# Two columns per VectorE operation: fetching node columns by bitwise AND and XOR in a two-layer graph network

## The edit

VectorE fetches three tiles a turn in both layers (groups 2, 4 and 6), where it fetched two (3 and 5). ScalarE fetches two in layer 0 (3 and 5, before 4 and 6) and one in layer 1 (5, before 6). VectorE takes two columns in one operation on 32-bit words: the first column is a per-partition scalar, ANDed with the pair (-1, 0), and the result is XORed with the second column in both places; this leaves (first XOR second, second). When all 64 pairs of a tile are there, one operation XORs the second of each pair into the first, which gives the first column back. It waits for the last pair by a semaphore of VectorE's own.

```diff
-VEC_PICKED = ({3: (0, 0, 0, 1, 1, 1, 2, 2), 5: (2, 3, 3, 3, 3, 4, 4, 4)},
-              {3: (0, 0, 0, 1, 1, 1, 2, 2), 5: (2, 3, 3, 3, 3, 4, 4, 4)})
-ACT_PICKED = ({4: (0, 0, 0, 1, 1, 1, 2, 2), 6: (2, 3, 3, 3, 4, 4, 4, 5)},
-              {6: (0, 0, 1, 1, 2, 2, 3, 3)})
+VEC_PICKED = ({2: (0, 0, 0, 0, 1, 1, 1, 1), 4: (2, 2, 2, 2, 3, 3, 3, 3), 6: (4, 4, 4, 4, 5, 5, 5, 5)},
+              {2: (0, 0, 0, 0, 1, 1, 1, 1), 4: (2, 2, 2, 2, 3, 3, 3, 3), 6: (4, 4, 4, 4, 5, 5, 5, 5)})
+ACT_PICKED = ({3: (0, 0, 0, 1, 1, 1, 2, 2), 5: (2, 3, 3, 3, 3, 4, 4, 4)},
+              {5: (0, 0, 1, 1, 2, 2, 3, 3)})
...
-                    for e, col in zip(edges_of, cols):
-                        ins = copy(turned[:, SLOTS[u], e:e + 1], col)
-                    if c + 1 == len(steps):
-                        ins.then_inc(picked[u], 1)
+                    fetch(layer, m, u, edges_of, cols)
...
+            pool.iota(first_only[:], pattern=[[1, 2]], base=-1, channel_multiplier=0).then_inc(ident_made, 1)
...
+            def fetch(layer, m, u, edges_of, cols):
+
+                first_alone = first_only[D:2 * D] if layer == 0 else first_only[0:D]
+                for e, one, two in zip(edges_of[::2], cols[::2], cols[1::2]):
+                    ins = dve.scalar_tensor_tensor(out=turned_bits[:, SLOTS[u], e:e + 2], in0=first_alone,
+                                                   scalar=one.bitcast(I32), in1=two.bitcast(I32).to_broadcast([D, 2]),
+                                                   op0=ALU.bitwise_and, op1=ALU.bitwise_xor)
+                if edges_of[-1] + 1 == P:
+
+                    ins.then_inc(pairs_made[u], 1)
+                    pairs = turned_bits[:, SLOTS[u], :].rearrange("d (e o) -> d e o", o=2)
+                    dve.wait_ge(pairs_made[u], m)
+                    carry_wait(dve)
+                    dve.tensor_tensor(pairs[:, :, 0], pairs[:, :, 0], pairs[:, :, 1], ALU.bitwise_xor
+                                      ).then_inc(picked[u], 1)
...
-                    pick_columns(dve, dve.tensor_copy, VEC_PICKED, 0, t, u)
+                    pick_columns(dve, fetch, VEC_PICKED, 0, t, m, u)
...
-                    pick_columns(dve, dve.tensor_copy, VEC_PICKED, 1, t, u)
+                    pick_columns(dve, fetch, VEC_PICKED, 1, t, m, u)
```

More of the change, by code:

```diff
@@ L129, in build @@
         turned = sb("turned", [D, PICKS, P])
+        turned_bits = turned.ap().bitcast(I32)
+        first_only = sb("first_only", [P, 2], I32)
         idx = sb("idx", [P, RING, TILES], I32)
@@ L204, in build @@
         attr_up = ring_sem("attr_up")
-        picked_up = ring_sem("picked_up")
+        picked_up = {u: sem(f"picked_up{u}") for u in SLOTS}
         ew_in = ring_sem("ew_in")
@@ L212, in build @@
         B_spread = ring_sem("B_spread")
-        picked = ring_sem("picked")
+        picked = {u: sem(f"picked{u}") for u in SLOTS}
+        pairs_made = {u: sem(f"pairs_made{u}") for u in sorted({*VEC_PICKED[0], *VEC_PICKED[1]})}
         res_in = sem("res_in")
@@ L285, in window_start, with pick_columns @@
             return eng.snap(start, min_val=0, max_val=N_PAD)
-        def pick_columns(eng, copy, picked_here, layer, t, step):
+        def pick_columns(eng, fetch, picked_here, layer, t, m, step):
             for u, steps in picked_here[layer].items():
@@ L403, in _ @@
             pool.iota(lane_i[:], pattern=[[0, 1]], base=0, channel_multiplier=1).then_inc(ident_made, 1)
-            pool.wait_ge(ident_made, 3)
+            pool.iota(first_only[:], pattern=[[1, 2]], base=-1, channel_multiplier=0).then_inc(ident_made, 1)
+            pool.wait_ge(ident_made, 4)
             pool.affine_select(out=ident[:], in_=ident[:], compare_op=ALU.not_equal, fill=1.0, base=0,
@@ L495, in load_next_batch @@
                               ).then_inc(res_in, 16)
-            def copy_column(out, col):
-                return act.activation(out, col, ACT.Copy)
+            def fetch(layer, m, u, edges_of, cols):
+                for e, col in zip(edges_of, cols):
+                    ins = act.activation(turned[:, SLOTS[u], e:e + 1], col, ACT.Copy)
+                if edges_of[-1] + 1 == P:
+                    ins.then_inc(picked[u], 1)
             def turn0(k, t, m, own):
@@ L502, in turn0 @@
                     relu(m, u)
-                    pick_columns(act, copy_column, ACT_PICKED, 0, t, u)
+                    pick_columns(act, fetch, ACT_PICKED, 0, t, m, u)
             def batch0(s, c, m):
@@ L548, in turn1 @@
                     relu(m, u)
-                    pick_columns(act, copy_column, ACT_PICKED, 1, t, u)
+                    pick_columns(act, fetch, ACT_PICKED, 1, t, m, u)
             def window_on(k):
@@ L572, in _ @@
             first_credit(pe, seg_done, B_spread)
-            pe.wait_ge(ident_made, 4)
+            pe.wait_ge(ident_made, 5)
             pe.wait_ge(dve_setup, 3)
@@ L710, in _ @@
             dve.tensor_reduce(high_g[:], dst_rows, AX.X, ALU.max).then_inc(dve_setup, 1)
-            dve.wait_ge(ident_made, 4)
+            dve.wait_ge(ident_made, 5)
             dve.wait_ge(dve_setup, 2)
```

## What the kernel has to compute

```python
def gnn0(x):                       # layer 0
    msg = relu(x[src] + edge_attr)                    # 200000 x 64
    agg = segment_sum(msg, dst)                       # 12500 x 64
    return relu(((1 + eps) * x + agg) @ W.T + b)
def gnn1(h):                       # layer 1
    m = relu(concat([h[src], h[dst], e]) @ W1 + b1) @ W2 + b2
    return segment_sum(m, dst)
x = layernorm(x + gnn0(x))
x = layernorm(x + gnn1(x))
```

## Baseline

| what | value |
|---|---|
| median of 3 runs | 3741.77 us (3739.46 to 3742.13) |
| profiled execution, its time | 3740.85 us |
| profiled execution, its span | 3739.0 us |
| GpSimd busy | 2768.2 us, 74%, 2940 instructions |
| TensorE busy (matmul) | 2288.2 us, 61% |
| ScalarE busy | 1916.1 us, 51% |
| VectorE busy | 1840.3 us, 49%, 16430 instructions |
| chain that ended last | POOL 65%, issue 24%, DVE 4%, PE 3% |

### Profiler output for the unedited kernel

How to read it: one execution, slowest core, us unless ns; L and a number is a source line. 1 busy time by engine, 2 the same in 40 slices (tenths; PEclk the granted TensorE clock), 3 DMA queues, 4 the chain that set the end, 5 groups by cost and what they waited for, 6 DMA issues and landing times.

```text
span 3739.0 us, 72987 instructions
## 1 busy us (share of the span) xinstructions
PE 2288.2 (61%) x11195; PEld 1914.9 (51%) x11196; DVE 1840.3 (49%) x16430; ACT 1916.1 (51%) x11738; POOL 2768.2 (74%) x2940
## 2 busy tenths in 40 slices
PE   3565556566556555565565666665766766665666
PEld 2443444444444444344365656665666656665565
DVE  5454545454455545455444444444544444454454
ACT  4454545464555546455454545544644555464554
POOL 7777777777777777777477777777777777777775
PEclk8665666566666666666556656556655666666666
DMA  4222222222222222222122222322322222222322
GB/s 118 66 62 60 63 65 63 61 64 66 63 62 63 65 63 62 63 66 63 43 77 70 77 72 73 82 69 73 82 73 77 77 73 77 73 82 64 82 77 56
DMA packets 237463, 260.61 MB, mean 70 GB/s; under 512 B 134348, under 2 KB 145580, under 8 KB 236944
## 3 DMA queue, kind: packets, MB, share of 16 engines
q1 hardware_dynamic: 129400, 135.75, 12.4%
q0 software_dynamic: 93824, 96.26, 11.8%
q10 hardware_dynamic: 13784, 24.83, 2.1%
HBM read 243.66 MB, written 12.93 MB: 69 GB/s over the span
## 4 chain that ended last, share of the span: by engine, by line
POOL 65%; issue 24%; DVE 4%; PE 3%; DVEq 2%; ACT 1%; POOLq 1%; DMA 0%; ACTq 0%; SPq 0%
POOL gat L415 65%; DVE turned L302 2%; PE sum_ps L591 1%; DVEq L295 1%; PE z_ps L670 1%; DVEq L300 1%; PE z_ps L603 1%; POOLq L312 0%; PE wide_ps L644 0%; DVEq L334 0%; DVE x_b L823 0%; DVE gat L832 0%; PE z_ps L613 0%; DVE hot L773 0%; PE z_ps L623 0%
## 5 line engine op out<-in xcount | busy, mean ns | idle before, releaser
L415 POOL DMA_INDIRECT gat<-A_dram,idx x1480 | 1396.5, 944 | 491.8 <-issue 491.8
L415 POOL DMA_INDIRECT gat<-in_x,idx x1452 | 1370.8, 944 | 448.7 <-issue 442.3
L591 PE MATMUL sum_ps<-hot,msg 128*64 128x96 f32 (+1 forms) x6272 | 1014.3, 348 | 580.3 <-ACT msg L483 574.4
L302 DVE COPY turned<-nodes 64x1 f32 x14336 | 969.4, 149 | 716.4 <-issue 712.1
L591 PEld LDWEIGHTS sum_ps<-hot,msg 128*64 128x64 f32 (+1 forms) x6272 | 921.9, 214 | 677.5 <-ACT msg L483 667.4
L498 ACT ACTIVATE turned<-nodes 64x1 f32 x10752 | 1058.5, 186 | 342.1 <-issue 339.8
L670 PE MATMUL z_ps<-B_win,attr 97*128 97x64 f32 x3136 | 646.2, 394 | 435.5 <-ACT attr L540 435.4
L670 PEld LDWEIGHTS z_ps<-B_win,attr 97*128 97x128 f32 x3136 | 615.7, 302 | 472.9 <-ACT attr L540 259.3
L483 ACT ACTIVATE msg<-gat 128x512 f32<-128x512 f32 x392 | 246.2, 628 | 708.1 <-DVE gat L835 518.2
L773 DVE TENSOR_TENSOR hot<-dst_rel,wide_ps 128x768 f32<-128x768 f32 x392 | 367.5, 943 | 301.3 <-issue 301.3
L832 DVE TENSOR_TENSOR gat<-z_ps,gat 128x512 f32<-128x512 f32 x392 | 256.2, 653 | 488.9 <-PE z_ps L623 161.7
(11 more groups left out here) (83 smaller groups left out, 775.0 us busy)
## 6 DMA issues: line engine op xcount, KB each, us to landing
attr<-in_dst_row SPq DMA_DIRECT2D x196, 384.0 KB
attr<-in_ea SPq DMA_DIRECT2D x196, 256.0 KB
gat<-A_dram,idx POOLq DMA_INDIRECT x1480
gat<-in_x,idx POOLq DMA_INDIRECT x1452
idx<-in_src SPq DMA_DIRECT2D x395, 4.0 KB
B_win<-B_dram SPq DMA_DIRECT2D x196, 24.0 KB
x_b<-in_x ACTq DMA_DIRECT2D x15, 224.0 KB, 2.8
x_b<-x_dram ACTq DMA_DIRECT2D x15, 224.0 KB, 2.9
```

The lines of the kernel that those rows point to most:

```text
L302: ins = copy(turned[:, SLOTS[u], e:e + 1], col)
L415: pool.indirect_dma_start(out=gat[:, u, j * D:(j + 1) * D], out_offset=None, in_=table[:, :], in_offset=bass.IndirectOffsetOnAxis(ap=idx[: ...
L591: mm = pe.matmul(sum_ps[u % 2][0:rows, 0:WIN], msg[:, u, j, 0:rows], hot[:, u, j, :], start=(j == 0), stop=(j == TILES - 1))
```

## Expected

The prediction took GpSimd as the bound before and VectorE's longer turn as the cost after: +98 us in layer 0 and -20 us in layer 1, together 3820 us, between 3675 and 4040.

## Measured

New time over old: 1.1422, so slower.

| what | before | after |
|---|---|---|
| median | 3741.69 us (4 runs) | 4273.67 us (4271.48 to 4274.35, 4 runs) |
| ratio | | 1.1422, 95% interval 1.1402 to 1.1442 |
| span of the profiled execution | 3739.0 us | 4272.5 us |
| GpSimd busy | 2768.2 us, 74% | 2716.8 us, 64% |
| VectorE busy | 1840.3 us, 49% | 2485.5 us, 58% |

The account below looks back on a forecast made before the run.

Parts of the forecast that it names:

- 1.25 us a gather: GpSimd's gathers follow one another every 1.25 us; 56 fewer would save 70 us if GpSimd stays the bound.
- some 5 us to spare: In two turns of layer 0, VectorE stood waiting for a gather for only 4.80 us.
- The price of a pointer: VectorE's pair operations read a column through a scalar pointer, about 0.05 us each; an operation was estimated at 0.12 us.
- The join: On VectorE, each of three tiles a turn ends in a joining operation, estimated at 0.35 us.
- The trip over TensorE: Each of VectorE's three tiles a turn also ends in a trip over PE that cost 0.88 us before.
- slower operations hide a part of the address work: VectorE's chunk: 0.96 us of operations, gap 0.55 us; 33 us a turn, 4.5 us more than before.
- 7 was forecast: Layer 0: two turns go from 130 to 137 us, 3.5 us a turn more, +98 us in all.
- the 0.7 us: Layer 1 was to end some 0.7 us a turn shorter, -20 us in all.
- 3.9 us of waits: In layer 1 VectorE waited for gathers 108.1 us over 28 turns, 3.9 us a turn.
- The rival: Pointer free, address work hidden behind operations: VectorE keeps up with 51 gathers a turn, 3672 us; faster had chance 0.34.

## Afterwards

### Why the prediction was wrong

**The main cause.** VectorE fetches columns in chunks of 16, and for each chunk it first puts 16 column addresses into registers; an operation that takes a pair of columns needs as many addresses as two copies did. This address work, and not the operations, sets the distance from one chunk to the next. It went from 2.08 us to 1.87, while VectorE's chunks went from 16 to 24 a turn (a third tile of 128 columns). Its turn outgrew GpSimd's 51 or 52 gathers, and GpSimd now waits for it. With the addresses loaded once a turn instead of 24 times, and everything else as in the changed kernel, it took 3685.0 us in place of 4273.67, and VectorE's idle time in front of the pairs fell from 794.0 us to 44.1. With the pairs kept but the old plan of two tiles a turn it took 3733.67 us, 0.2% less than before; with three tiles by single copies 4479.88. So the third tile lost the time, and the pairs won some back.

The traces also hold VectorE's register instructions with their times. The medians of chunks that follow each other within a step, in us from a chunk's first operation to the next chunk's:

| | 16 copies (before) | 8 pairs (changed) | a constant in place of the pointer, all 16 addresses used | a constant, 8 addresses used |
|---|---|---|---|---|
| until the next chunk's load of addresses begins | 0.58 | 0.36 | 0.36 | 0.35 |
| the load | 1.10 | 1.10 | 1.10 | 1.10 |
| from its end to the next first operation | 0.40 | 0.41 | 0.40 | 0.60 |
| distance of chunks | 2.08 | 1.87 | 1.86 | 2.05 |
| operations of a chunk, busy | 1.10 | 1.18 | 0.67 | 0.67 |

The next load begins while the operations still run and takes 1.10 us whatever they do. All that halving their number saves is in the first row, 0.21 us a chunk.

**What held.** GpSimd set the pace before, at 1.25 us a gather, and VectorE had some 5 us to spare in two turns of layer 0; once its load grew by more, it became the bound. The price of a pointer was forecast at 0.05 us an operation and came out at 0.064: without it 8 operations took 0.67 us in place of 1.18. The forecast compared two different operations of the layer norm, so that it came so near is partly luck. The join was put at 0.35 us and cost 0.29, 49 us in all. The trip over TensorE stayed at 0.88 us. That the gathers themselves don't slow down held too: 944 ns each before, 944 or 945 after.

**What failed.** The step was that slower operations hide a part of the address work, so that a chunk costs 0.96 us of operations and 0.55 of gap, 1.51 us from chunk to chunk and 33 us a turn. The operations took 1.18 us and the gap 0.69, 1.87 us from chunk to chunk: four chunks in a step are 3 x 1.87 + 1.18 = 6.8 us, six steps 40.7 us, 7.8 us a turn more than forecast. Over 56 turns that is 437 us, and 3820 + 437 = 4257 us, near the 4273.67 measured. In layer 0 the mended sum fits: 23 us more for two turns was measured where 7 was forecast, and 7 + 2 x 7.8 = 22.6.

In layer 1, forecast to end 0.7 us a turn or 20 us in all shorter, 207 us were lost, where the mended step gives 28 x 7.8 - 20 = 198. But the 0.7 us doesn't follow from the prediction's own terms: 4.5 us more for the chunks and 1 for joins and trips, less 3.9 us of waits, are 1.6 us a turn longer, 45 us in all. With that the mended sum is 4322 us, 48 above the measured time, so the nearness of 4257 is in part luck.

The gap was read from ScalarE's copies, 342.1 us over 672 chunks or 0.51 us, and carried over to VectorE as if it depended on the length of the operations in front alone. This average mixes chunks inside a step with those at its start. Inside a step, in the kernel before, ScalarE's chunks look so (start, busy us, operation, idle before it):

```profile
1016.90 1.57 ACT L498 ACTIVATE turned<-nodes 64x1 f32 x16
1018.86 1.57 ACT L498 ACTIVATE turned<-nodes 64x1 f32 x16 [0.38 <-issue]
```

So a sign of what failed stood in the trace before: ScalarE's copies took 1.57 us a chunk against VectorE's 1.10 and its gap was 0.38 us against 0.98, but the distance of its chunks was nearly the same, 1.95 us against 2.08. I took the smaller gap for a gain instead of reading the sum of both. When a constant took the pointer's place, with the same 16 addresses in use, the operations fell to 0.68 us and the gap grew to 1.19: the distance stayed 1.87 us. The operations run in the shadow of the address work.

The Trainium skill, page "Advanced Engine Details and Errata", section "Sequencer Loop", describes how an engine's sequencer reads an instruction and, if it is one for the engine, pushes it into a queue, where it waits for semaphores and for what it needs. The traces agree: the sequencer begins the next load 0.36 us after a chunk's first operation, whether the eight operations take 1.18 us or 0.67. For one- and two-source operations the Trainium skill, page "Vector Engine (DVE) Microarchitecture Reference", section 5.2, states about 75 ns an instruction after queue overlap, besides some 1 ns a column. The trace is close: the operations without a pointer, two columns each, start 0.072 us apart.

**The rival.** The way to a faster kernel that the prediction named, a free pointer and hidden address work for 3672 us, needed the second half only: with 23 of 24 address loads left out but the pointer kept, 3685.0 us.

**What stays open.** What makes up the 1.10 us of a load wasn't tested. VectorE's loads of 7 registers in the changed kernel's trace took 1.06 us, so a chunk of more than 16 addresses might cost little more; no run tried it.

### What to carry to other kernels

Where operations are so small that an engine is idle by "issue" between them, count the time from one group to the next, not the operations' time: halving the operations of a chunk here saved 0.21 us of 2.08, because each column kept its address. To see whether issuing or running bounds such a group, make the operation cheaper and look whether the gap grows by the same amount. And before giving a second engine more work to relieve the bound, read how long that engine stands waiting for the bound itself (here some 5 us in 130), and not its busy share (49%).

### What the runs showed that was not expected

With the pointer replaced by a constant, half of the addresses fell out of use, and the kernel became slower, 4448.68 us in place of 4273.67: 8 single register operations (0.60 us) came in place of three instructions that handled all 16 addresses (0.41 us), and the chunk's distance rose from 1.87 to 2.05 us. Here 8 addresses one by one cost more time than 16 in three instructions.

The pairs with two tiles a turn gained 0.2% (ratio 0.9978, 0.9968 to 0.9988) although GpSimd stayed the bound: its longest pause, between the two layers, fell from 41.0 to 32.8 us, 8.2 of the 8.75 us gained.
